# Rows of one embedding table by 0/1 matrices on TensorE instead of gathers, and another table's rows by SyncE

**Profile.** The page is one execution under the profiler, slowest core; times in us unless marked ns, Lnnn a source line. Parts: engine busy times, 40 slices in busy tenths (PEclk is TensorE's granted clock), DMA queues, the critical chain, the costliest instruction groups (busy, mean ns, idle before and its releaser), DMA issues.

```text
span 534.4 us, 13519 instructions
## 1 busy us (share of the span) xinstructions
PE 336.9 (63%) x4944; PEld 210.7 (39%) x4944; DVE 96.7 (18%) x105; ACT 121.7 (23%) x181; POOL 387.4 (72%) x415
## 2 busy tenths in 40 slices
PE   3096616965688627885369735697268862685536
PEld 2064313642436314462236423264144631463223
DVE  6021201221211211112012111111121121121201
ACT  2032301323123211323113221240312321132211
POOL 6777777777777777777777777777777777777730
PEclk9558758597668856588586975668766875879857
DMA  7433433434343333434333343333434333343420
GB/s 161 67 56 54 76 55 55 74 53 75 53 72 54 73 54 54 73 55 72 53 67 59 55 72 53 71 56 55 71 54 73 53 74 53 53 75 55 72 33 20
DMA packets 23049, 33.62 MB, mean 63 GB/s; under 512 B 12047, under 2 KB 13967, under 8 KB 23037
## 3 DMA queue, kind: packets, MB, share of 16 engines
q0 software_dynamic: 13056, 26.76, 33.8%
q10 hardware_dynamic: 5132, 5.08, 2.8%
q1 hardware_dynamic: 4850, 1.64, 1.4%
HBM read 29.26 MB, written 4.19 MB: 63 GB/s over the span
## 4 chain that ended last, share of the span: by engine, by line
POOL 72%; issue 23%; PE 2%; DMA 1%; DVE 1%; ACT 0%; POOLq 0%; DVEq 0%
POOL rows L218 72%; PE out_ps L296 1%; DMA rows<-in_L_rec_emb_tables_dram,row_idx 1%; PE gram_ps L284 1%; DMA raw_idx<-in_r_emb_indices_dram 0%; PE trans_ps L275 0%; POOLq L67 0%; DVE vecT L419 0%; DVE prod L428 0%; ACT pairs L364 0%; ACT vecT L354 0%; PE pair_ps L291 0%; ACT out_sb L368 0%; DVE pairT L430 0%; ACT prod L357 0%
## 5 line engine op out<-in xcount | busy, mean ns | idle before, releaser
L218 POOL DMA_INDIRECT rows<-in_L_rec_emb_tables_dram,row_idx x408 | 386.6, 948 | 126.3 <-issue 124.2
L275 PE MATMUL trans_ps<-ident,rows 128*128 128x128 f32 x416 | 88.6, 352 | 101.8 <-DMA rows<-in_L_rec_emb_tables_dram,row_idx 67.5
L275 PEld LDWEIGHTS trans_ps<-ident,rows 128*128 128x128 f32 x416 | 60.6, 178 | 143.3 <-issue 102.9
L419 DVE COPY vecT<-trans_ps 128x512 f32<-128x512 f32 (+1 forms) x56 | 61.2, 1094 | 296.4 <-PE trans_ps L275 296.4
L354 ACT ACTIVATE vecT<-trans_ps 128x512 f32<-128x512 f32 (+1 forms) x56 | 62.0, 1107 | 115.2 <-PE trans_ps L275 115.2
L296 PE MATMUL out_ps<-wp_pair,pairT 117*128 117x512 f32 (+1 forms) x96 | 72.6, 918 | 10.4 <-DVE pairT L430 10.4
L284 PE MATMUL gram_ps<-vecT 128*27 128x27 f32 x4096 | 63.1, 209 | 23.1 <-ACT vecT L354 6.9
L284 PEld LDWEIGHTS gram_ps<-vecT 128*27 128x27 f32 x4096 | 53.7, 120 | 35.8 <-issue 25.8
L244 PE MATMUL mlp_ps<-features,w_sb 14*128 14x256 f32 x64 | 35.5, 652 | 31.0 <-DMA wp_pair<-in_L_rec_Wp_dram 16.4
L248 PE MATMUL mlp_ps<-h,w_sb 128*128 128x256 f32 x128 | 43.4, 501 | 0.0
L296 PEld LDWEIGHTS out_ps<-wp_pair,pairT 117*128 117x128 f32 (+1 forms) x96 | 25.8, 285 | 43.0 <-issue 29.0
(11 more groups left out here) (28 smaller groups left out, 67.5 us busy)
## 6 DMA issues: line engine op xcount, KB each, us to landing
rows<-in_L_rec_emb_tables_dram SPq DMA_DIRECT2D x1024, 0.5 KB
rows<-in_L_rec_emb_tables_dram,row_idx POOLq DMA_INDIRECT x408, 3.4
out_dram<-out_sb ACTq DMA_DIRECT2D x16, 256.0 KB, 2.9
w_sb<-in_L_rec_W_dram ACTq DMA_DIRECT2D x1, 512.0 KB
wp_pair<-in_L_rec_Wp_dram SPq DMA_DIRECT2D x14, 26.0 KB
wp_mlp<-in_L_rec_Wp_dram SPq DMA_DIRECT2D x1, 256.0 KB
w_sb<-in_L_rec_W_dram ACTq DMA_DIRECT2D x1, 128.0 KB
wp_pair<-in_L_rec_Wp_dram SPq DMA_DIRECT2D x6, 18.0 KB
```

What stands on the lines that cost most here:

```text
L218: pool.indirect_dma_start(out=rows[s][:, n, :], out_offset=None, in_=table_rows, in_offset=bass.IndirectOffsetOnAxis(ap=row_idx[:, n, t:t ...
L275: mm = pe.transpose(trans_ps[g % 2][:, n % GROUP, :], rows[s][:, n, :], ident[:, :])
L419: dve.tensor_copy(vecT[s][:, :, 1 + GROUP * k:1 + GROUP * k + m].rearrange("d b n -> d n b"), trans_ps[0][:, 0:m, :]).then_inc(copied_dve, 1)
```

**Timings so far.**

- time, median of 3 runs: 534.22 us (533.99 to 534.35)
- the profiled execution: own time, span: 536.22 us, 534.4 us
- GpSimd (POOL) busy: 387.4 us
- TensorE matmuls (PE) busy: 336.9 us
- ScalarE (ACT), VectorE (DVE) busy: 121.7 us, 96.7 us
- mean granted clock of TensorE: 0.728 of full
- chain that ended last: POOL 72%, issue 23%, PE 2%
- start of the last gather: 513.36 us
- PE at L275 waiting for gathers: 67.5 us in 22 waits
- SyncE's queue waiting for `near_free` (L193): 74.8 us in 7 waits

**Task.**

```python
h = relu(dense @ W0 + b0)                 # 13 -> 512
h = relu(h @ W1 + b1)                     # 512 -> 256
b_mlp_out = h @ W2 + b2                   # 256 -> 128
emb = vmap(lambda tbl, idx: tbl[idx])(emb_tables, emb_indices)
T = concatenate([b_mlp_out[:, None, :], transpose(emb, (1, 0, 2))], axis=1)
Z = einsum('bnd,bmd->bnm', T, T)
Z_flat = Z[:, row, col]                   # upper triangle, 351 values
return concatenate([b_mlp_out, Z_flat], axis=1) @ Wp + bp    # 479 -> 512
```

**Patch.** Table 25 (`PICKED`) is no longer gathered. The whole table is loaded once into SBUF as 50 cuts of 125 rows, and the indices of that table are broadcast to all partitions. VectorE compares each step's 256 indices with the row numbers of 5 cuts at a time, which gives 0/1 matrices in a ring of two sets; TensorE multiplies every cut with its matrix and sums the 50 products in PSUM, which is the transposed rows of both tiles. Half of a step's products stand between the dense network's blocks of slot 0, the other half in the step before. The rows that SyncE fetches for odd tiles are now those of table 23. Four operations on VectorE that prepare SyncE's addresses have another form.

```diff
-    BY_ROW = TABLES - 1
+    PICKED = TABLES - 1
+    BY_ROW = PICKED - 2
+    CUT = 125
+    CUTS = VOCAB // CUT
+    SET = 5
+    SETS = CUTS // SET
+    RING = 2
+    AHEAD = 5
+    BESIDE = 3
...
     def group_tables(k):
-        return range(k * GROUP, min(TABLES, (k + 1) * GROUP))
+        return range(k * GROUP, min(PICKED, (k + 1) * GROUP))
...
 sync:
+            for k in range(CUT_LOADS):
+                cuts = slice(k * LOADED, (k + 1) * LOADED)
+                for a, b in ((0, EVEN), (EVEN, CUT)):
+                    sp.dma_start(hot_table[a:b, cuts, :],
+                                 tables[PICKED, :, :].rearrange("(p c) d -> p c d", c=CUTS)[a:b, cuts, :])\
+                        .then_inc(table_loaded[k], 16)
...
 tensor:
+            def hot_rows(i, first, last):
+                for c in range(first, last):
+                    if c % LOADED == 0:
+                        pe.wait_ge(table_loaded[c // LOADED], 32)
+                    if c % SET == 0:
+                        pe.wait_ge(hot_made, SETS * i + c // SET + 1)
+                    mm = pe.matmul(hot_ps[:, 0:SLOTS * P], hot_table[:, c, :], hot[0:CUT, c % (RING * SET), :],
+                                   start=(c == 0), stop=(c == CUTS - 1))
+                    if c % SET == SET - 1:
+                        mm.then_inc(hot_used, 1)
+            pe.wait_ge(denseT_copied, TILES // 4)
+            hot_rows(0, 0, AHEAD * SET)
...
                         if s == 0:
                             mlp_block(i, k)
-                        if k == GROUPS - 1:
-                            pe.wait_ge((copied_dve, copied_act)[(g - 1) % 2], GROUPS * i + (g - 1) // 2 + 2)
+                            if k < SETS - AHEAD:
+                                hot_rows(i, (AHEAD + k) * SET, (AHEAD + k + 1) * SET)
+                        else:
+                            hot_rows(i + 1, BESIDE * (k + 1), min(BESIDE * (k + 2), AHEAD * SET - 2))
...
 scalar:
+            act.dma_start(hot_raw[:, :], indices[PICKED:PICKED + 1, :].to_broadcast([P, BATCH])).then_inc(hot_loaded, 16)
...
+                        if s == 0 and k == SETS - AHEAD:
+                            act.wait_ge(hot_used, SETS * (i + 1))
+                            for z in range(SLOTS):
+                                act.activation(vecT[z][:, :, 1 + PICKED], hot_ps[:, z * P:(z + 1) * P], ACT.Copy)\
+                                    .then_inc(hot_copied, 1)
...
 vector:
-            dve.tensor_scalar(near_start[:, :, :], near_wrapped[:, :, :], float(ROW_BYTES), None, ALU.mult)\
-                .then_inc(near_step, 1)
+            dve.scalar_tensor_tensor(out=near_start[:, :, :], in0=near_wrapped[:, :, :], scalar=float(ROW_BYTES),
+                                     in1=zero[0:1, :].unsqueeze(2).to_broadcast([1, STEPS, P]),
+                                     op0=ALU.mult, op1=ALU.add).then_inc(near_step, 1)
...
+            def hot_set(i, q):
+                if type(i) is not int or q >= RING:
+                    dve.wait_ge(hot_used, SETS * i + q - RING + 1)
+                cuts = slice(q * SET, (q + 1) * SET)
+                made = hot[0:CUT, (q % RING) * SET:(q % RING + 1) * SET, :]
+                dve.tensor_tensor(made, hot_row[0:CUT, bass.ds(i, 1), :, :].rearrange("q i s p -> q i (s p)")
+                                  .to_broadcast([CUT, SET, SLOTS * P]),
+                                  cut_row[0:CUT, cuts].unsqueeze(2).to_broadcast([CUT, SET, SLOTS * P]),
+                                  ALU.is_equal).then_inc(hot_made, 1)
+            for q in range(AHEAD + RING):
+                hot_set(0, q)
...
-                    if s == ROW_SLOT:
-                        dve.wait_ge(transposed, SLOTS * GROUPS * (i + 1))
-                        dve.sem_inc(near_free, 1)
+                        if s == ROW_SLOT and BY_ROW in group_tables(k):
+                            dve.wait_ge(transposed, SLOTS * GROUPS * i + g + 1)
+                            dve.sem_inc(near_free, 1)
+                        if s == 0 and k <= 2:
+                            hot_set(i, AHEAD + RING + k)
+                        if s == 0 and 3 <= k <= 4:
+                            hot_set(i + 1, k - 3)
+                        if s == 1 and k in (0, 2, 3):
+                            hot_set(i + 1, {0: 2, 2: 3, 3: 4}[k])
+                        if s == 1 and k == 5:
+                            hot_set(i + 1, AHEAD)
...
+                hot_set(i + 1, AHEAD + 1)
```

More of the change, by code:

```diff
@@ L51, in recommender_kernel @@
     ROW_BYTES = 4 * D
-    PIECES = [(0, 2), (2, 13), (13, TABLES)]
+    PICKED = TABLES - 1
+    BY_ROW = PICKED - 2
+    PIECES = [(0, 2), (2, 13), (13, PICKED)]
+    CUT = 125
[5 more added lines that the diff above has]
+    BESIDE = 3
+    assert CUT * CUTS == VOCAB and SET * SETS == CUTS and SETS % RING == 0
+    CUT_LOADS = 5
+    LOADED = CUTS // CUT_LOADS
+    EVEN = CUT // 16 * 16
     idx_columns = indices.rearrange("n (p t) -> p n t", t=TILES)
@@ L80, in recommender_kernel @@
         ident = sb("ident", [P, P])
[L81 to L87, removed]
+        raw_idx = sb("raw_idx", [P, PICKED, TILES], i32)
+        clamped = sb("clamped", [P, PICKED, TILES])
+        table_i = sb("table_i", [P, PICKED], i32)
+        table = sb("table", [P, PICKED])
+        table_plus = sb("table_plus", [P, PICKED, TILES])
+        row_idx = sb("row_idx", [P, PICKED, TILES], i32)
+        limits = sb("limits", [P, 3])
         near_clamped = sb("near_clamped", [1, STEPS, P])
@@ L90, in recommender_kernel @@
         near_start = sb("near_start", [1, STEPS, P], i32)
+        cut_i = sb("cut_i", [P, CUTS], i32)
+        cut_row = sb("cut_row", [P, CUTS])
+        hot_raw = sb("hot_raw", [P, BATCH], i32)
+        hot_row = sb("hot_row", [P, STEPS + 1, SLOTS, P])
+        hot_table = sb("hot_table", [CUT, CUTS, D])
+        hot = sb("hot", [P, RING * SET, SLOTS * P])
+        near_raw = hot[0:1, 0:BATCH // (SLOTS * P), :].rearrange("a r c -> a (r c)").bitcast(i32)
         dense_sb = sb("dense_sb", [P, TILES, FEATURES])
@@ L102, in recommender_kernel @@
         wp_pair = sb("wp_pair", [PAIRS + 1, CHUNKS, OUT])
-        rows = [sb(f"rows{s}", [P, TABLES, D]) for s in range(SLOTS)]
+        rows = [sb(f"rows{s}", [P, PICKED, D]) for s in range(SLOTS)]
         vecT = [sb(f"vecT{s}", [P, P, N]) for s in range(SLOTS)]
@@ L113, in recommender_kernel @@
         out_ps = ps("out_ps", [P, OUT])
-        mlp_ps = ps("mlp_ps", [P, 2, 512])
+        mlp_ps = ps("mlp_ps", [P, 512])
+        hot_ps = ps("hot_ps", [P, 512])
+        dense_ps = [mlp_ps, hot_ps]
         idx_loaded = [sem(f"idx_loaded{k}") for k in range(len(PIECES))]
@@ L130, in recommender_kernel @@
         idx_ready = sem("idx_ready")
+        limits_ready = sem("limits_ready")
+        cut_i_ready = sem("cut_i_ready")
+        cut_ready = sem("cut_ready")
+        hot_loaded = sem("hot_loaded")
+        table_loaded = [sem(f"table_loaded{k}") for k in range(CUT_LOADS)]
+        hot_step = sem("hot_step")
+        hot_made = sem("hot_made")
+        hot_used = sem("hot_used")
+        hot_copied = sem("hot_copied")
         near_loaded = sem("near_loaded")
@@ L180, in _ @@
                 sp.dma_start(raw_idx[:, first:last, :], idx_columns[:, first:last, :]).then_inc(idx_loaded[k], 16)
-            sp.dma_start(near_raw[:, :, :], indices[BY_ROW:BY_ROW + 1, :].rearrange("a (p t) -> a p t", t=TILES))\
-                .then_inc(near_loaded, 16)
+            sp.dma_start(near_raw, indices[BY_ROW:BY_ROW + 1, :]).then_inc(near_loaded, 16)
+            for k in range(CUT_LOADS):
[4 more added lines that the diff above has]
+                        .then_inc(table_loaded[k], 16)
             sp.dma_start(wp_mlp[:, :], wp[0:D, :]).then_inc(wp_loaded, 16)
@@ L205, in _ @@
             pool.memset(ident[:, :], 0.0).then_inc(ident_zeroed, 1)
-            pool.iota(table_i[:, :], [[1, TABLES]], base=0, channel_multiplier=0).then_inc(table_i_ready, 1)
+            pool.iota(table_i[:, :], [[1, PICKED]], base=0, channel_multiplier=0).then_inc(table_i_ready, 1)
+            pool.iota(cut_i[:, :], [[1, CUTS]], base=0, channel_multiplier=CUTS).then_inc(cut_i_ready, 1)
             pool.wait_ge(ident_zeroed, 1)
@@ L231, in _ @@
                     pe.wait_ge(denseT_copied, t // 4 - 1)
-                mm = pe.matmul(mlp_ps[0:FEATURES, (t // 4) % 2, (t % 4) * P:(t % 4 + 1) * P],
+                mm = pe.matmul(dense_ps[(t // 4) % 2][0:FEATURES, (t % 4) * P:(t % 4 + 1) * P],
                                dense_sb[:, t, :], ident[:, :], start=True, stop=True)
@@ L235, in _ @@
                     mm.then_inc(denseT_done, 1)
+            def hot_rows(i, first, last):
[10 more added lines that the diff above has]
+            hot_rows(0, 0, AHEAD * SET)
             pe.wait_ge(mlp_loaded, MLP_LOADS * 16)
             def mlp_block(i, c):
-                pe.wait_ge(mlp_copied, MLP_EV * i + max(c, 1))
-                dst = mlp_ps[:, c % 2, 0:SLOTS * P]
```

(63 more changed lines are left out.)

**Outcome.** The kernel now needs 10.4% more time.

The kernel takes 590.17 us (589.72 to 591.51), where it took 534.21 us: the ratio is 1.1036, 95% interval 1.1013 to 1.1059. It is 10% slower.

A forecast was written before the change was run, and what follows sets the result against it. GpSimd's gathers, issued almost without a break, were taken to bound the kernel; 16 fewer at 1.25 us each take 20.0 us off the chain, with the 21 us after the last gather kept, giving 514 us, range 510 to 527 us.

The forecast's parts named there:

- the strongest way to slower: VectorE beside GpSimd: 87 two-input compares each hold a gather, 0.7 us each, adding 60 us; any slowdown over 0.2% got 0.15.
- The 20 us saved by 16 gathers fewer: GpSimd's chain: one gather fewer a tile, 16 at 1.25 us each, takes 20.0 us off the span.
- What follows the last gather: End of the kernel, after GpSimd's last gather: 21 us, expected to stay.
- The reading that compares leave gathers alone: VectorE beside GpSimd: gathers of 1.72 and 1.66 us ended 0.12 us after a TENSOR_SCALAR; the two-input operation need not hold either.
- The 1.5 us from the replaced TENSOR_SCALARs: VectorE operations beside two long gathers: those TENSOR_SCALARs go, which may return 1.5 us.
- TensorE just under GpSimd's pace: TensorE's steps: most added products fall into its 8 to 9 us of waits a step, so GpSimd still sets the pace.
- the products were priced at half: TensorE: 50 added products a step at 0.24 to 0.45 us each, 12 to 23 us of a step's 61 us.
- the clock, which rose as forecast: TensorE's mean clock, 0.73 before, rises as gaps close; staying lower, some 66 us a step, would end near 550 us.
- SyncE's rows and the table's load: Kernel start: loading the table's 3.2 MB delays tile 0 and SyncE's rows, perhaps taking back about 1.5 us.

**Why the prediction was wrong.**

The forecast was 514 us, 510 to 527 us; measured were 590.17 us. What it named as the strongest way to slower, two-input compares that hold the gathers beside them, ending near 575 us, is what happened.

**The main cause: VectorE's compares hold GpSimd's gathers.** Both inputs of a compare lay in SBUF. Each of the 84 compares, or runs of compares, that ran while gathers were issued held one gather until some 0.82 us before that gather's end, and together they added 70.8 us to GpSimd, which sets the end of the kernel. Shown by moving only the compares' 50 row numbers to PSUM: the compares lasted as long (1492 ns) and all products remained, no gather beside a compare was long any more, the last gather started at 503.2 in place of 573.0 us, and the kernel took 531.85 us. The added products are not the cause: with four fifths of them left out, and the row numbers still in SBUF, the kernel took 575.75 us.

**The 20 us saved by 16 gathers fewer: right.** GpSimd's pace between held gathers stayed at 1.25 us for one, and without the holds by the compares the gathers ended 10 us earlier than in the kernel before (503.2 for 513.4 us), with 10.0 us of holds at the start still in it. At the start of the kernel before 1.6 us were held, so the gathers gained 10.2 + 8.4 = 18.6 us by their smaller number. What follows the last gather, which the forecast kept at 21 us, was 16.7 us; why was not tried.

**The reading that compares leave gathers alone: this is the step that failed.** It rested on two long gathers at the start of the kernel before. Both ended about 0.12 us after a one-input TENSOR_SCALAR, and the prediction put both down to that. But the second one, from 10.73 to 12.39 us, also ended 0.85 us after a two-input SCALAR_TENSOR_TENSOR (10.33 + 1.21 = 11.54 us), and 0.82 us is the very distance at which the compares let go of a gather. Two causes fitted that row, and the forecast went by one of them. The first long gather had no two-input operation beside it, and it ended 0.83 us (10.42 - 9.59) after a TENSOR_SCALAR that started with it:

```profile
8.69 0.90 DVE L399 TENSOR_SCALAR near_clamped<-near_raw 1x1024 f32<-1x1024 int32 x1
```

So an operation with one input seems to hold a gather as well, as the prediction thought; what failed is that it let the two-input ones off. No run here tried the one-input kind by itself. The price of the rival that the prediction named, of compares that hold gathers, 0.7 us a compare, was worked out well: 70.8 / 87 = 0.81 us.

The Trainium skill, "SBUF — State Buffer", section "Who interferes with whom", says that a VectorE instruction with two SBUF inputs contends with a GpSimd instruction that reads SBUF, since its second input comes through the read interface that the two engines share. By that rule the compares hold whatever of GpSimd reads SBUF, and a gather reads its row numbers there; the traces agree, with 70.8 us of holds with both inputs in SBUF and none by compares with one of them in PSUM. The same section infers that `tensor_tensor` does not stall the making of descriptors. The runs don't settle that: gathers are held when they start beside a compare, but 37 gathers in which a compare started later took 0.94 to 0.95 us, and no trace shows which part of a gather makes its descriptors.

**The 1.5 us from the replaced TENSOR_SCALARs: hardly any came back, and a larger loss at the start had no price.** The operations that stand in their place have two inputs in SBUF, and the gathers beside them (2.01 and 0.99 us) still lost 1.1 us in place of 1.5. The three larger operations that prepare the compares, which the forecast left out, cost 8.8 us more in three gathers (4.67, 3.41 and 3.54 us). In all the start lost 10.0 us to long gathers, where it had lost 1.6 us.

**TensorE just under GpSimd's pace: the products were priced at half.** The forecast took 0.24 to 0.45 us for one added product, from dense products with 256 columns: eight records in 1.89 and 3.62 us. But the trace records an fp32 product as two matmuls (425 products are x850), so eight records are four products, at 0.47 and 0.91 us each. The added products took 235.0 us, 0.55 us each: 12.5 us for the 25 at the start, and (235.0 - 12.5) / 8 = 27.8 us a step in place of 12 to 23. About half of that was paid by the clock, which rose as forecast, from a mean of 0.728 to 0.916 of full, with fewer gaps in TensorE's work; TensorE's waits took up the rest. With the compares' row numbers in PSUM, TensorE was busy 270.3 of 308.0 us from 195 to 503 us, at a granted clock of 0.97, almost always the higher of its two levels (2.4 GHz), and all that is not an added product cost it (447.2 - 222.8) / 8 = 28 us a step, where it had been 336.9 / 8 = 42 us. Of the 67.5 us in which it had waited for gathers, nothing was left.

No slack was left, though. In that kernel TensorE's step took 61.1 us against GpSimd's 61.2 us, and its late start, 40.3 in place of 27.3 us for the first block of the dense network, which the forecast let come out about even, had no slack to be made up in: 27.8 us followed the last gather. With four fifths of the products left out as well, 17.4 us followed it, and the time was 521.66 us. So even without the compares' holds the forecast of 514 us would have been too low, by 18 us (531.85 us, on a chip where the kernel before took 537.13 us, 3 us more than on the first). In the kernel as measured this does not show: GpSimd, held up, left TensorE 35.8 us of waits for gathers.

**SyncE's rows and the table's load: no price to be seen.** No wait of TensorE for SyncE's rows is in the trace after the change, and TensorE's first product waited for a compare, not for the table.

**What to carry to other kernels.**

Where GpSimd's gathers are the bound, count every VectorE instruction with two SBUF inputs at what is left of it when a gather starts beside it; one operand in PSUM (531.85 us here), or shorter instructions (533.85 us with each compare in five), takes most of that away. Copies out of PSUM held no gather here, but don't take operations with one SBUF input for harmless: a gather of 1.72 us in the kernel before ran beside none but such. When a trace offers one overlap as evidence that two engines don't disturb each other, work out the distance from the end of each candidate; if the row excludes none of them, put a price on each. Before a row's time is divided by its count, compare the count with what the program issues: here one fp32 product is two records.

**What the runs showed of the hardware.**

- An indirect gather of 128 rows of 512 bytes takes 0.94 us on GpSimd. If it starts while a compare with two SBUF inputs runs, it ends only 0.81 to 0.83 us after the compare (83 of 84). A compare that starts 0.2 to 0.9 us into a gather leaves it at 0.94 to 0.95 us (37 gathers); so a gather is held almost at its beginning.
- The hold ends with the instruction, even if the next one of its kind follows at once: beside a run of five compares of 0.42 us a gather took 0.99 us.
- With the second input in PSUM the compare of 125 x 1280 elements takes the same 1.49 us, and holds nothing: 88 gathers that started beside one took 0.94 to 0.95 us.
